# Clamping squared norms by a maximum over (value, constant) pairs instead of an elementwise maximum with an immediate

## The diff under test

The squared norms are stored with a second value beside each, which is set to 1e-24 once. The clamp is then a maximum reduction over the innermost axis of two, from 16 values per partition to 8, into a tile of its own, which GpSimd's power reads.

```diff
-        norm2 = part(4 * HPC).rearrange("p (b n) -> p b n", b=4)
-        rnorm = part(4 * HPC).rearrange("p (b n) -> p b n", b=4)
+        norm2 = part(4 * HPC).rearrange("p (b n k) -> p b n k", b=2, k=2)
+        rnorm = part(2 * HPC).rearrange("p (b n) -> p b n", b=2)
+        guarded = part(2 * HPC).rearrange("p (b n) -> p b n", b=2)
...
-            nc.vector.memset(vals[:, :, DH:VA], 1.0)
+            nc.vector.memset(norm2[:, :, :, 1], 1e-24)
+            nc.vector.memset(vals[:, :, DH:VA], 1.0).then_inc(cleared, 1)
+            dve.wait_ge(cleared, 2)
...
-                nc.vector.tensor_reduce(norm2[:, n, :], sq[:, n, :].rearrange("p (h d) -> p h d", h=HPC), AX_X,
+                nc.vector.tensor_reduce(norm2[:, n, :, 0], sq[:, n, :].rearrange("p (h d) -> p h d", h=HPC), AX_X,
                                         ALU.add).then_inc(norm_sum, 1)
                 dve.wait_ge(norm_sum, primed(nxt * 2 + n + 1))
 
-                nc.vector.tensor_scalar(norm2[:, n, :], norm2[:, n, :], 1e-24, None, ALU.max).then_inc(norms, 1)
+                nc.vector.tensor_reduce(guarded[:, n, :], norm2[:, n], AX_X, ALU.max).then_inc(norms, 1)
...
-                nc.gpsimd.tensor_tensor(rnorm[:, n, :], norm2[:, n, :], half[:, 0:HPC], ALU.pow).then_inc(rnorms, 1)
+                nc.gpsimd.tensor_tensor(rnorm[:, n, :], guarded[:, n, :], half[:, 0:HPC], ALU.pow).then_inc(rnorms, 1)
```

## The program it belongs to

```python
def l2norm(t):
    return t / jnp.maximum(jnp.linalg.norm(t, axis=-1, keepdims=True), 1e-12)

def attn_layer(x, Wqkv, qs, ksc, Wo):
    qkv = x @ Wqkv
    q, k, v = jnp.split(qkv, 3, -1)
    ...
    q = l2norm(q) * qs
    k = l2norm(k) * ksc
    ...
    q = q * cos * scale + rotate_half(q) * sin * scale
    k = k * cos * inv + rotate_half(k) * sin * inv
    out = local_attention(q, k, v)
```

## Where the time went without the edit

| | before |
|---|---|
| median of 3 runs | 3627.47 us (3627.27 to 3628.02) |
| span of the profiled execution | 3621.4 us |
| TensorE matmul busy | 3462.4 us, 96% |
| VectorE busy | 2565.4 us, 71% |
| ScalarE busy | 1545.6 us, 43% |
| GpSimd busy | 1561.7 us, 43% |
| chain that ended last, by engine | PE 75%, DVE 17%, issue 5%, ACT 2%, POOL 1% |
| of it the clamp, L1053 | 2% |

### Its profile

How to read it: one execution, slowest core, us unless ns; L and a number is a source line. 1 busy time by engine, 2 the same in 40 slices (tenths; PEclk the granted TensorE clock), 3 DMA queues, 4 the chain that set the end, 5 groups by cost and what they waited for, 6 DMA issues and landing times.

```text
span 3621.4 us, 64786 instructions
## 1 busy us (share of the span) xinstructions
PE 3462.4 (96%) x21404; PEld 2926.8 (81%) x21404; DVE 2565.4 (71%) x5217; ACT 1545.6 (43%) x2756; POOL 1561.7 (43%) x1213
## 2 busy tenths in 40 slices
PE   6999899999999999999999999999999999999998
PEld 5888688887788887788887888887888877888876
DVE  3554887765887756878756877856877856877755
ACT  3433444444444434444444444434444434444443
POOL 0000666630666630666620766611666612666610
PEclk8887899999999999999999999999999999999998
DMA  2000100001000001000001000000000001000001
GB/s 66 30 24 28 37 1 0 0 14 35 24 0 0 0 14 42 17 0 0 0 21 36 17 0 0 0 25 32 17 0 0 0 25 32 16 0 0 0 31 64
DMA packets 63187, 58.74 MB, mean 16 GB/s; under 512 B 29892, under 2 KB 54592, under 8 KB 63040
## 3 DMA queue, kind: packets, MB, share of 16 engines
q1 hardware_dynamic: 63040, 56.88, 5.3%
HBM read 52.67 MB, written 4.19 MB: 16 GB/s over the span
## 4 chain that ended last, share of the span: by engine, by line
PE 75%; DVE 17%; issue 5%; ACT 2%; POOL 1%; DVEq 0%; DMA 0%; POOLq 0%; SPq 0%; ACTq 0%
PE bank L320 14%; PE bank L322 13%; PE bank L321 13%; PE bank L616 9%; PE bank L666 5%; DVE work L1044 4%; PE bank L650 3%; DVE work L1046 3%; DVE work L1049 3%; PE bank L659 3%; PE bank L642 3%; DVE work L1053 2%; PE bank L517 2%; PE bank L611 2%; PE bank L559 2%
## 5 line engine op out<-in xcount | busy, mean ns | idle before, releaser
L1232 POOL TENSOR_TENSOR work<-work 128x512 f32<-128x512 f32 x384 | 487.8, 1270 | 987.6 <-DVE work L1046 985.2
L1236 POOL TENSOR_TENSOR work<-work,half 128x8 f32<-128x8 f32 x384 | 644.1, 1677 | 29.2
L320 PE MATMUL bank<-wqkv,xs 128*128 128x512 f32 x1156 | 507.3, 439 | 16.5 <-DVE work L1046 11.5
L322 PE MATMUL bank<-wqkv,xs 128*128 128x512 f32 x1156 | 458.7, 397 | 0.0
L616 PEld LDWEIGHTS bank<-work 64*128 64x128 f32 x3072 | 370.1, 187 | 109.4 <-issue 109.4
L321 PE MATMUL bank<-wqkv,xs 128*128 128x512 f32 x1156 | 456.3, 395 | 0.0
L616 PE MATMUL bank<-work 64*128 64x128 f32 x3072 | 443.7, 285 | 0.0
L1240 POOL TENSOR_TENSOR work<-work 128x512 f32<-128x512 f32 x384 | 400.6, 1043 | 30.1
L666 PEld LDWEIGHTS bank<-work 128*128 128x128 f32 x3072 | 394.1, 194 | 23.5 <-issue 7.4
L666 PE MATMUL bank<-work 128*128 128x65 f32 x3072 | 393.4, 272 | 5.2 <-ACT work L861 5.2
L1044 DVE TENSOR_TENSOR work<-bank,rope_q 128x256 f32<-128x256 f32 x772 | 289.5, 416 | 130.5 <-ACT work L837 110.4
(11 more groups left out here) (135 smaller groups left out, 6974.5 us busy)
## 6 DMA issues: line engine op xcount, KB each, us to landing
work<-in_L_ffn_Wqkv_dram SPq DMA_DIRECT2D x42, 512.0 KB, 3.6
work<-in_L_ffn_W_dram SPq DMA_DIRECT2D x24, 341.0 KB, 3.2
work<-in_L_ffn_Wo_dram SPq DMA_DIRECT2D x14, 512.0 KB, 3.4
work<-in_x_dram SPq DMA_DIRECT2D x32, 128.0 KB, 2.1
work<-in_L_ffn_W_dram SPq DMA_DIRECT2D x6, 512.0 KB
work<-in_ctx_dram SPq DMA_DIRECT2D x16, 128.0 KB, 2.1
x_after_xattn<-work SPq DMA_DIRECT2D x16, 128.0 KB, 1.9
work<-x_after_xattn SPq DMA_DIRECT2D x8, 256.0 KB, 2.8
```

The costliest lines, as they stand in the source:

```text
L320: pe.matmul(out_ap, lhs(0), rhs(0), start=first, stop=False)
L322: return pe.matmul(out_ap, lhs(1), rhs(0), start=False, stop=last)
L1232: nc.gpsimd.tensor_tensor(qkr[:, n, :], m1[:, n, :], m2[:, n, :], ALU.add).then_inc(rope_sum, 1)
L1236: nc.gpsimd.tensor_tensor(rnorm[:, n, :], norm2[:, n, :], half[:, 0:HPC], ALU.pow).then_inc(rnorms, 1)
```

## Expected

In the attention stages TensorE was taken as busiest, standing still once per pair of units until VectorE normalised an attention output. Removing that wait of 52 to 68 us gave 3627.5 - 62 = 3565 us, range 3535 to 3595.

## Timing with the edit

The edit saved 1.7% of the run time.

| | before | after |
|---|---|---|
| median | 3627.74 us (3627.27 to 3628.46, 4 runs) | 3565.4 us (3563.94 to 3566.25, 4 runs) |
| span of the profiled execution | 3621.4 us | 3562.1 us |
| TensorE matmul busy | 3462.4 us | 3453.6 us |
| VectorE busy | 2565.4 us | 2431.0 us |
| GpSimd busy | 1561.7 us | 1557.4 us |

The ratio of the times is 0.9831, 95% interval 0.9817 to 0.9845: 62.3 us faster.

A forecast was written before the change was run, and what follows sets the result against it.

The forecast's parts named there:

- the old clamp's time was waiting for GpSimd's addition: Clamp L1053 on VectorE: its 631 ns average is not work; it ends just as GpSimd's addition L1232 ends.
- it was the immediate form: Clamp L1053: its immediate form waits for GpSimd to finish, while reductions beside the same additions show no such stretch.
- About 180 ns for the new clamp, 174 us less VectorE time: VectorE: the pairwise maximum takes about 180 ns instead of 631, over 386 clamps 174 us less, little of it on the path.
- K's clamp is 0.7 us shorter and Q's gives about 0.5 us more: Ahead of output normalisation L1096: both savings end it over 1 us sooner, so TensorE's 0.63 us wait vanishes.
- GpSimd's power starts when its addition ends either way, so that nothing else moves much: GpSimd after addition L1232: power's start unchanged; only a few microseconds from smaller VectorE waits, extra memset under 1 us.
- the gain is TensorE's wait, 52 to 68 us: Transposes L650 behind L1096, 84 places: removing the wait gains 52 to 68 us; TensorE has no further slack.
- The rival, that the reduction waits as well or slows GpSimd's addition, with 3636 us: New clamp: VectorE gains nothing, the longer operation adds some 0.05 us in 84 places; chance of slower 0.03.

## Afterwards

### Why the prediction was right, and where its steps were off

The main cause: VectorE's elementwise clamp of 8 values stood still until GpSimd's 128x512 addition had ended, and where this happened to K's clamp, directly ahead of the output normalisation, TensorE waited behind it. The reduction that takes its place does not wait for GpSimd: 170 ns in the mean, where the clamp took 631. The kernel went from 3627.74 to 3565.4 us (ratio 0.9831, 0.9817 to 0.9845), and TensorE's 52.1 us of waiting for that normalisation, in 84 places, vanished. TensorE's transposes, which need the normalised output, start 0.70 us sooner, counted from the start of the matmuls before them, in each of these places, 59 us in all.

**That the old clamp's time was waiting for GpSimd's addition: right, and shown.** With GpSimd's addition cut to half its columns (the other half of the rotated queries and keys left out) and the clamp left as it was, the clamp fell from 631 to 289 ns and the kernel to 3556.04 us. The clamp's end followed the addition's: 1470.56 against 1470.54 us. By the Trainium skill, page SBUF — State Buffer, section Who interferes with whom, a tensor_scalar in a two-port mode and a GpSimd instruction exclude each other for the whole instruction, whoever starts first, and a tensor_reduce never contends on this chip. The traces agree: 0.18 us for a clamp that started 0.11 us ahead of the addition, 1.28 us for one that started 0.04 us behind it, 169 to 171 ns for all 386 reductions. They do not show which mode the clamp ran in.

**That it was the immediate form: too narrow.** The prediction laid the wait to the immediate. An elementwise maximum with a stored tile of constants waited as long (629 ns) and left the kernel at 3627.44 us, so storing the constant is not what helps; the reduction is. Keeping the immediate and only giving the output a tile of its own gave 632 ns and 3626.43 us. The same section of the page says that an instruction with two SBUF inputs contends with a GpSimd instruction that reads SBUF, and the 629 ns agree with it.

**About 180 ns for the new clamp, 174 us less VectorE time: right for the clamp, not for the engine.** The clamp takes 170 ns and gave back 177.9 us. VectorE's busy time fell by 134.4 us, since the cast behind Q's clamp now meets the same addition: 664 ns instead of 214 in 72 of its 97 instances. The wait for GpSimd was partly passed on to the next instruction.

**That K's clamp is 0.7 us shorter and Q's gives about 0.5 us more: the first right, the second a step that failed.** With K's clamp alone changed the kernel took 3568.72 us (0.9834), almost the whole gain. With Q's alone it took 3639.39 us, 0.33% slower than before (1.0033, 1.002 to 1.0046). In half of the units VectorE casts the next input right behind Q's clamp, and there the cast takes over Q's wait. These are the units in which TensorE waited, and the output normalisation came some 0.8 us sooner there, not over 1 us: the 0.70 us that the transposes gained and a slack of 0.09. The sum survived this error because K's part by itself covers the wait of 0.63 us.

**That GpSimd's power starts when its addition ends either way, so that nothing else moves much: a step that failed, though without harm to the sum.** In the kernel before, the power waited for the clamp and started 0.11 us after the addition's end (1509.26 to 1509.37); with the reduction it starts at its end, 0.15 us sooner. Where Q's clamp alone was changed, this turned an order: in the units without these casts, K's clamp had started 0.11 us ahead of K's addition, and now the addition came 0.15 us sooner and the clamp 0.04 us behind its start. K's clamp went from 527 to 1016 ns on average, and TensorE waited in 138 places instead of 84. In the changed kernel the same shift does no harm, since K's clamp is then a reduction too.

**That the gain is TensorE's wait, 52 to 68 us: right.** The measured gain is 62.3 us, and TensorE's idle time is 50.5 us smaller. When two reductions that no one waits for were put behind K's clamp in the changed kernel, 3613.8 us were measured and TensorE waited again in 84 places for 41.3 us: VectorE's time ahead of this normalisation is what counts. It also shows how little room is left there: some 0.09 us in the units with the casts. The same reductions at another place were not tried.

**The rival, that the reduction waits as well or slows GpSimd's addition, with 3636 us,** is refuted by its 169 to 171 ns beside the running addition, and by the addition's mean of 1270 ns in both kernels. Its price was also added up wrongly: 0.05 us in 84 places is 4 us, which makes 3632 us and not 3636.

### What to carry to other kernels

A tiny VectorE instruction that takes nearly 4 times what a reduction of its size takes (631 and 170 ns), and ends with a GpSimd instruction, is waiting, not working. A reduction over (value, constant) pairs can take the place of a small maximum without that wait; an elementwise operation with a stored constant could not, here. Its worth is read at the one instance behind which the busiest engine stands still, and one should look at which instruction comes next, as it may inherit the wait, and at which engine is released sooner and now starts first: shortening the instance off the path alone made this kernel slower.

### What the runs showed of the hardware beyond what was expected

A tenth of a microsecond in the order of starts decides over a full microsecond: 0.18 us for the clamp that started 0.11 us ahead of GpSimd's addition, 1.28 us for the one 0.04 us behind. The early one was not free of GpSimd either. It started within the multiplication L1240 and ended 0.04 us after it (1519.71 and 1519.67 us), just in time to go before the addition. All 108 of K's clamps in the kernel before that began within a multiplication ended 25 to 37 ns after that multiplication's end, whether this took 0.17 us or, as here, 1.00 us:

```profile
385.97 1.04 POOL L1240 TENSOR_TENSOR work<-work 128x512 f32<-128x512 f32 x1
386.03 1.00 DVE L1053 TENSOR_SCALAR work<-work 128x8 f32<-128x8 f32 x1
```

GpSimd's power of 128x8 values did not hold VectorE up as its additions did. In the timeline of the kernel before, a subtraction with both inputs in SBUF starts 0.21 us into the power and takes 0.29 us, the shortest that it takes anywhere (291 ns):

```profile
1505.23 1.69 POOL L1236 TENSOR_TENSOR work<-work,half 128x8 f32<-128x8 f32 x1
1505.44 0.29 DVE L1030 TENSOR_TENSOR xs<-X,xs 128x128 fp32r<-128x128 f32 x1
```

With Q's clamp alone changed, the six clamps of K that fell wholly within a power took 171 to 174 ns. Why the power differs from the addition was not tried.
